# Last stage of a graph network: eleven places for the middle rows in place of five

### Which function is being tuned?

```python
h = jnp.maximum(_layernorm(x, axis=-1), 0.0)
x = x + _L0_gnn_ref(h, edge_index, edge_type_4, ...)      # relational layer
h = jnp.maximum(_layernorm(x, axis=-1), 0.0)
x = x + _L1_gnn_ref(h, edge_index, ...)                   # attention layer
# the end of _L1_gnn_ref:
combined = jnp.concatenate([fwd, bwd], axis=1)            # two attention sums, 6250 x 512
fused = combined @ W_fuse + b_fuse
mean = jnp.mean(fused, axis=0)
var = jnp.mean(jnp.square(fused - mean), axis=0)
normed = (fused - mean) * jax.lax.rsqrt(var + BN_EPS) * bn_gamma + bn_beta
return jax.nn.relu(normed)
```

### Which lines change?

The buffer `mid` gets six places in place of five, all loaded at the start of the stage. Five more places are laid over buffers of the first half: two over `comb`, loaded once all its transposes are done (`s_t`), two over `combT` and one over `wf`, loaded once all products are done (`s_f`). Groups 11 and 12 take the first two places again, after the stores of groups 0 and 1. The reciprocals `inv` move from a buffer of their own into `recs`, which an earlier stage has left.

```diff
--- before.py
+++ after.py
@@ -1422,7 +1422,7 @@
     GB = 4
     GN = GB * P
     NFULL = (NB + GB - 1) // GB
-    RING = 5
+    EARLY = 6
     sides = acc[:, 0:2 * NB * TW].rearrange("p (d w) -> p d w", d=2)
     heads = acc[:, 0:2 * NB * TW].rearrange("p (d j c) -> p d j c", d=2, c=HW)
     groups = [range(i * GB, min((i + 1) * GB, NB)) for i in range(NFULL)]
@@ -1430,22 +1430,28 @@
         wf = sb(ctx, "wfF", [P, KD, D])
         vec = sb(ctx, "vecF", [4 * KD, P])
         cols = sb(ctx, "colsF", [P, 4, KD])
-        inv = sb(ctx, "invF", [P, 2, NB * H])
+        inv = g["recs"][:, :, 0:NB * H]
         comb = sb(ctx, "combF", [P, 2 * GB, D])
         combT = sb(ctx, "combTF", [P, 2, KD, GN])
         stats = sb(ctx, "statsF", [P, KD, NFULL, 6])
         mv = sb(ctx, "mvF", [P, KD, 2])
         scale = sb(ctx, "scaleF", [P, KD])
         shift = sb(ctx, "shiftF", [P, KD])
-        mid = sb(ctx, "midF", [P, RING, GB, D])
+        mid = sb(ctx, "midF", [P, EARLY, GB, D])
         p_t = ps(ctx, "p_tF", [P, KD, 512])
         p_f = ps(ctx, "p_fF", [P, KD, 512])
         (s_vec, s_w, s_vecT, s_cols, s_inv, s_comb, s_t, s_combT, s_f, s_fused, s_stats, s_sd,
          s_chain, s_scale, s_shift, s_z, s_zT, s_y) = sems(
             ctx, "f_vec f_w f_vecT f_cols f_inv f_comb f_t f_combT f_f f_fused f_stats f_sd "
                  "f_chain f_scale f_shift f_z f_zT f_y")
-        s_mid = sems(ctx, " ".join(f"f_mid{i}" for i in range(RING)))
-        s_out = sems(ctx, " ".join(f"f_out{i}" for i in range(RING)))
+        s_mid = sems(ctx, " ".join(f"f_mid{i}" for i in range(EARLY)))
+        s_out = sems(ctx, "f_out0 f_out1 f_out_rest")
+        places = [mid[:, i] for i in range(EARLY)]
+        places += [comb[:, i * GB:(i + 1) * GB] for i in range(2)]
+        places += [combT[:, i].rearrange("p c n -> p (c n)").rearrange("p (j f) -> p j f", f=D) for i in range(2)]
+        places += [wf[:]]
+        NPLACE = len(places)
+        assert NFULL - NPLACE <= 2
         block = ctx.enter_context(nc.Block())
 
         def fused(i, f):
@@ -1468,9 +1474,15 @@
                 sp.dma_start(vec[KD * (i + 1):KD * (i + 2)], rows_of(name)).then_inc(s_vec, 16)
             sp.dma_start(wf[:], a["L1_gnn_W_fuse"].rearrange("(k p) f -> p k f", p=P)).then_inc(s_w, 16)
             for i in range(NFULL):
-                if i >= RING:
-                    sp.wait_ge(s_out[i % RING], i // RING * 16)
-                sp.dma_start(mid[:, i % RING, 0:len(groups[i])], group_rows(g["mid_rows"], i)).then_inc(s_mid[i % RING], 16)
+                if i == EARLY:
+                    sp.wait_ge(s_t, KD * NFULL)
+                if i == EARLY + 2:
+                    sp.wait_ge(s_f, KD * NFULL)
+                if i >= NPLACE:
+                    sp.wait_ge(s_out[i - NPLACE], 16)
+                if i >= EARLY:
+                    sp.wait_ge(s_mid[i % EARLY], i // EARLY * 16)
+                sp.dma_start(places[i % NPLACE][:, 0:len(groups[i])], group_rows(g["mid_rows"], i)).then_inc(s_mid[i % EARLY], 16)
 
         @block.vector
         def _(dve):
@@ -1511,8 +1523,9 @@
                 dve.wait_ge(s_zT, k + 1)
                 i, j = k // GB, k % GB
                 if j == 0:
-                    dve.wait_ge(s_mid[i % RING], i // RING * 16 + 16)
-                V.tensor_tensor(mid[:, i % RING, j], p_t[:, k % KD], mid[:, i % RING, j], ALU.add).then_inc(s_y, 1)
+                    dve.wait_ge(s_mid[i % EARLY], i // EARLY * 16 + 16)
+                at = places[i % NPLACE][:, j]
+                V.tensor_tensor(at, p_t[:, k % KD], at, ALU.add).then_inc(s_y, 1)
 
         @block.scalar
         def _(act):
@@ -1539,7 +1552,7 @@
 
             def store(i):
                 act.wait_ge(s_y, groups[i][-1] + 1)
-                act.dma_start(group_rows(a["out"], i), mid[:, i % RING, 0:len(groups[i])]).then_inc(s_out[i % RING], 16)
+                act.dma_start(group_rows(a["out"], i), places[i % NPLACE][:, 0:len(groups[i])]).then_inc(s_out[min(i, 2)], 16)
 
             for i in range(NFULL):
                 if i >= 3:
@@ -1548,8 +1561,8 @@
                     S.activation(fused(i, f), fused(i, f), ACT.Relu, scale=scale[:, f:f + 1], bias=shift[:, f:f + 1]).then_inc(s_z, 1)
             for i in range(NFULL - 3, NFULL):
                 store(i)
-            for u in range(RING):
-                act.wait_ge(s_out[u], 16 * len(range(u, NFULL, RING)))
+            for u, n in enumerate((1, 1, NFULL - 2)):
+                act.wait_ge(s_out[u], 16 * n)
 
         @block.tensor
         def _(pe):
```

### Where does the old version spend its time?

How to read it: one execution, slowest core, us unless ns; L and a number is a source line. 1 busy time by engine, 2 the same in 40 slices (tenths; PEclk the granted TensorE clock), 3 DMA queues, 4 the chain that set the end, 5 groups by cost and what they waited for, 6 DMA issues and landing times. The chain is left out here.

```text
span 5560.3 us, 91661 instructions
## 1 busy us (share of the span) xinstructions
PE 4835.6 (87%) x23609; PEld 3408.2 (61%) x23609; DVE 3977.6 (72%) x9003; ACT 1995.1 (36%) x7016; POOL 2677.0 (48%) x2794
## 2 busy tenths in 40 slices
PE   9999967888889889999997888888888878878797
PEld 4444445666666667777765666666666666656554
DVE  4988875444444456555549998999899889898943
ACT  7211110000000024444434554455445545544534
POOL 0000037777777710000007777777777777777600
PEclk9999989999999999999998999889998999999998
DMA  3322257777777831111115555555555555555713
GB/s 142 121 102 104 100 172 226 233 235 235 233 232 235 211 91 60 55 61 53 61 42 139 137 137 138 138 136 137 138 138 137 136 137 138 136 137 138 123 46 148
DMA packets 328656, 767.47 MB, mean 138 GB/s; under 512 B 64588, under 2 KB 138076, under 8 KB 321820
## 3 DMA queue, kind: packets, MB, share of 16 engines
q0 software_dynamic: 163168, 497.60, 33.3%
q1 hardware_dynamic: 130348, 174.25, 10.9%
q10 hardware_dynamic: 34704, 90.53, 4.2%
HBM read 643.30 MB, written 118.83 MB: 137 GB/s over the span
## 5 line engine op out<-in xcount | busy, mean ns | idle before, releaser
L1159 POOL DMA_INDIRECT rowsE<-gat_rows,stageE x1856 | 1787.4, 963 | 1510.4 <-ACT stageE L1197 944.3
L698 POOL DMA_INDIRECT rowsB<-rel_rows,stageB x926 | 887.7, 959 | 1081.8 <-ACT stageB L681 780.3
L1377 PE MATMUL p_sE<-rowsE,hotE 128*128 128x260 f32 x3712 | 990.7, 426 | 0.0
L1225 ACT ACTIVATE rowsE<-rowsE,weightE 128x65 f32<-128x65 f32 x3712 | 915.2, 335 | 5.9 <-issue 0.9
L1377 PEld LDWEIGHTS p_sE<-rowsE,hotE 128*128 128x128 f32 x3712 | 767.3, 212 | 134.1
L826 PE MATMUL p_sumB<-rowsB,hotB 128*128 128x256 f32 x1852 | 576.1, 393 | 188.2 <-DMA rowsB<-rel_rows,stageB 98.4
L1397 PE MATMUL p_eE<-ident,rowsE 128*8 128x128 f32 x3712 | 498.3, 293 | 252.1 <-DMA rowsE<-gat_rows,stageE 251.8
L561 PE MATMUL p_oA<-acc,hTA 128*128 128x512 f32 x1568 | 685.6, 593 | 0.2 <-DMA acc<-in_L_gnn_rel_W 0.2
L809 DVE TENSOR_TENSOR acc<-acc,p_sumB 128x513 f32 x463 | 318.9, 689 | 512.2 <-PE p_sumB L827 507.7
L1397 PEld LDWEIGHTS p_eE<-ident,rowsE 128*8 128x8 f32 x3712 | 344.8, 96 | 382.5 <-DMA rowsE<-gat_rows,stageE 288.6
L826 PEld LDWEIGHTS p_sumB<-rowsB,hotB 128*128 128x128 f32 x1852 | 335.8, 192 | 396.9 <-DVE hotB L799 194.8
(11 more groups left out here) (201 smaller groups left out, 6245.6 us busy)
## 6 DMA issues: line engine op xcount, KB each, us to landing
placeE<-local_rows SPq DMA_DIRECT2D x464, 128.0 KB
rel_rows<-acc ACTq DMA_DIRECT2D x49, 1024.0 KB, 3.9
rowsE<-gat_rows,stageE POOLq DMA_INDIRECT x1856
rowsB<-rel_rows,stageB POOLq DMA_INDIRECT x926, 3.9
gat_rows<-tableC ACTq DMA_DIRECT2D x98, 134.0 KB, 1.9
xinA<-in_x SPq DMA_DIRECT2D x49, 256.0 KB, 2.6
turned_rows<-hTA SPq DMA_DIRECT2D x49, 256.0 KB, 4.2
in_order<-turned_rows SPq DMA_DIRECT2D x49, 256.0 KB, 4.6
```

The source lines that it names most:

```text
L698: nc.gpsimd.indirect_dma_start(out=rows[u][j][:, 0:D], out_offset=None, in_=g["rel_rows"], in_offset=bass.IndirectOffsetOnAxis(ap=stage[:, ...
L1159: nc.gpsimd.indirect_dma_start(out=rows[u5][:, t], out_offset=None, in_=g["gat_rows"], in_offset=bass.IndirectOffsetOnAxis(ap=stage[:, u5, ...
L1225: S.activation(at, at, ACT.Copy, scale=weight[:, v, j, H + h:H + h + 1]).then_inc(s_msg_act, 1)
L1377: m = T.matmul(p_s[:, i, 0:TW], hot[:, v, i * SG + j], rows[w][:, i * SG + j, 0:TW], start=(j == 0), stop=(j == SG - 1))
```

### What were the times without the change?

| what | value |
|---|---|
| median of three executions | 5552.31 us (5549.87 to 5562.43) |
| the profiled execution: time, span | 5562.09 us, 5560.3 us |
| first relu of the second half starts | 5497.57 us |
| last store is issued, end of the span | 5554.3 us, 5560.3 us |
| VectorE's wait for `midF<-mid_rows`, 5497 to 5561 us | 21.3 us in 7 waits |
| chain of waits: `PE p_fF L1579`, share of the span | 3% |
| chain of waits: `DMA midF<-mid_rows`, `DMA out<-midF` | 0.4%, 0.3% |
| median time from issue to landing, 5497 to 5561 us: load, store of 1 MB | 10.6 us, 11.8 us |

### What was expected?

Transfers at 408 GB/s were taken to bound the second half: 14.16 MB in 34.7 us in place of 50 move the end from 5560.3 to about 5542 us, 18 us less. The forecast was 5535 us, with 5527 to 5545 us.

### Did it help?

New time over old: 0.9974, so close to no change.

| what | before | after |
|---|---|---|
| median | 5560.71 us (nine executions, 5549.87 to 5565.05) | 5544.72 us (nine, 5535.66 to 5551.07) |
| ratio after to before | | 0.9974, 95% interval 0.9965 to 0.9983 |
| span of the profiled execution | 5560.3 us | 5547.4 us |
| first relu of the second half starts | 5497.57 us | 5499.75 us |
| from there to the end of the span | 62.73 us | 47.65 us |

The kernel became 0.26% faster (0.17 to 0.35%). The nine executions of before include the three told of ahead of the prediction; the other six all lie above the median of those three, so the median is now 5560.71 us.

The account below looks back on a forecast made before the run.

Parts of the forecast that it names:

- the transfers bound the second half: Last stage's second half: DMA share at its full 1.05 and 408 GB/s from 5520 us, VectorE busy 2.94 of 10.
- two loads would go into the stretch of the last products and three be in at the first store: Groups 6 to 10: two loads start about 5477 us, three (3.1 MB, about 8 us) at 5494.06, before the 5504.99 store.
- 1.31 MB would stay among the stores: Second half: only the loads of groups 11 and 12 stay among the 12.85 MB of stores, in place of 7.60 MB.
- nothing would be added ahead of the second half: The path ahead of 5497 us, where the second half starts, gets nothing added.
- The feared collision of early loads with ScalarE's table load and with code loading: Rival, right before the second half: the three loads issued at 5494 us collide; time about 5566 us; slower had 0.04.
- stores by themselves run much slower: Rival, second half: stores alone run below 408 GB/s, no gain is left, time about 5566 us; slower had 0.04.
- ScalarE as a second bound of the same size: Second half: about 2.8 us a group, 13 groups from 5497.57 us end near 5533; with the rest 5541 us.
- from 5560.3 to about 5542 us, 18 us less: The kernel's end: moves from 5560.3 us before to about 5542 us after the change, 18 us less.
- sum of bytes: Second half: 14.16 MB at 408 GB/s take 34.7 us in place of 50, from about 5507 to near 5542 us.
- the term for the last stores' landing: End of the second half, after ScalarE's groups: the last stores add 5 to 6 us, giving 5541 us.
- the base of 5552.31 us: Whole kernel before: median of three executions, taken as the forecast's base; their spread was 12.6 us.

### Why was the prediction right in its mechanism and too large in its size?

**The main cause.** The kernel became faster because 6.29 MB of loads left the stretch in which stores and loads saturate the DMA engines, at 408 GB/s. From the first relu of the second half to the end the profile shows 62.73 us before and 47.65 after: 15.08 us less, where 6.29 MB at that rate are 15.4. Two runs show that it is the bytes and not the number of places. With the eleven places kept but the five loads held until the first store had landed, the time was within 0.05% of before (ratio 0.9995, interval 0.9985 to 1.0005). With the five places kept but the later loads cut to a quarter of their bytes, the ratio was 0.9975 (0.9965 to 0.9985), the change's own 0.9974. The places matter because they let the loads go earlier.

**What held.** The prediction said that the transfers bound the second half, by the DMA share of 1.05 and the 408 GB/s; that two loads would go into the stretch of the last products and three be in at the first store; that 1.31 MB would stay among the stores; and that nothing would be added ahead of the second half. The trace after shows each: 101 GB/s in the stretch that had 1, 164 GB/s and falling in the microsecond before the first store is issued, two loads issued at 5511.45 us, and 201.48 us for the stage's first half against 201.08. The feared collision of early loads with ScalarE's table load and with code loading didn't come: the table load took 1.28 us in both traces, and from 5494 to 5508 us the trace after has no packet of an instruction queue. Nor do stores by themselves run much slower: over 25 us in which 9.91 of 10.16 MB were stores the rate was 407 GB/s. ScalarE as a second bound of the same size held too: the last stores are issued by 5538.4 us, 38.6 us after the first relu, where the forecast had 37.4.

**What failed: the term "from 5560.3 to about 5542 us, 18 us less".** It measured 15.08 us. The term set a modelled end against a measured one. Its sum of bytes (34.7 us from about 5507 us) gives 5542 us after; the same sum for before (50 us from 5507) gives 5557 us, not 5560.3. Model against model the saving is 15.3 us, and that is what came: 15.08. What the sum left out was there before the change and is still there after it. One piece is the dip in the rate where the first loads join the stores: 201 GB/s for 3 us before, 249 GB/s for 5 us after, 1.5 and 1.9 us lost against 407 or 408. The other is the time at the end when the rate has fallen off: before, 105 GB/s passed from 5558 to 5559 us and the span ended at 5560.3; after, 330 from 5544 to 5545 us and the span ended at 5547.4. Counted in full-rate time, 2.0 and 2.5 us are lost there. Against them stands that the stores' bytes flow from about 8.3 us after the first relu, not 9.4 as the forecast took it. In the forecast's other sum, by ScalarE, the term for the last stores' landing was too small: 5 to 6 us were given, and the last three took 9.5, 7.9 and 9.3 us, as they queue behind bytes still to be moved. With the two remaining loads left out a 1 MB store landed in 4.4 us, and from the first relu to the end it took 42.55 us.

**What failed too: the base of 5552.31 us.** The forecast of 5535 us, with 5527 to 5545, took the median of three executions of the kernel before as its base. Nine executions gave 5560.71, and nineteen later ones 5564.43. So the measured 5544.72 us lies at the upper edge of the range, 9.7 us over the point: 8.4 are the base, and 1.3 the saving, 17.3 us by the forecast and 16.0 between the medians of nine. By the ratio the saving is 14.4 (0.26% of 5552.31; 9.4 to 19.4 by its interval). That the time came out inside the range is owed to the range's width; the point missed by its base more than by its sum. The profiles show where such a spread can arise: over five kernels with the same code ahead of the last stage, one profile of each, the stage's second half started anywhere from 5489.31 to 5501.15 us. What makes the stages ahead differ stays open.

**Two issuing engines, one set of DMA engines.** The Trainium skill, "DMA: Bandwidth & Descriptors", section "Issuing engines are not separate DMA queues", says that transfers issued from different engines run on the same 16 DMA engines and interleave. The traces agree: SyncE issues the loads and ScalarE the stores, and their sum stays at 407 to 408 GB/s. With the five loads held until the first store had landed, the two queues shared 23 us evenly, 5507 to 5530 us (queue, packets, MB, share; q1 has the loads, q10 the stores):

```profile
q1 hardware_dynamic: 2357, 4.66, 52.4%
q10 hardware_dynamic: 2336, 4.65, 52.1%
```

There the two stores from `comb` took 21.5 us in the median to land, where with no load among them full stores took 4.3 to 5.4.

### What carries over to other kernels?

Where a stretch has its transfers at a steady limit, count the bytes in it: what is moved ahead of the stretch is worth its bytes at that rate, and more buffers are worth only what they let start earlier. Buffers that an earlier phase has finished with are places for that, if its last reader ends before the saturated stretch begins. When the sum is a model, subtract it from the same model of the kernel before, not from the measured end; and judge a change of a few tenths of a per cent by its own stretch of the trace, since the stages ahead of it can drift by nearly as much (here, in five profiles, the last stage's second half started up to 11.8 us apart, beside a gain of 15.1).

### What did the runs show of the hardware that was not expected?

When loads join a saturated stream of stores, the rate drops for some microseconds and then recovers to 407 or 408 GB/s. Before: 201 GB/s over 3 us (5511 to 5514). With the change: 249 over 5 us (5513 to 5518). With the five loads held until the first store had landed, one microsecond fell to 96 GB/s at a DMA share of 0.94, so the engines counted as busy and moved little. With the five places and the later loads cut to a quarter of their bytes, the dip is one microsecond long. The windows of these two (stretch, length, busy time of PE, PEld, DVE, ACT and POOL, clock, DMA share, GB/s):

```profile
5503.00:5504.00 1.00, 0.41 (x4) 0.41 (x5) 0.94 (x2) 1.00 (x2) 0.00 (x0) 1.00 0.94 96
5507.00:5508.00 1.00, 0.23 (x2) 0.23 (x3) 1.00 (x2) 1.00 (x3) 0.00 (x0) 1.00 0.88 186
```

In the long dips it is mostly loads that move. With the change, from 5513 to 5518 us, the loads (q1) have 71.4% of the engines' time and the stores (q10) 19.6%, where the 4 us before had moved 1.62 MB of stores (queue, packets, MB, share):

```profile
q1 hardware_dynamic: 469, 0.96, 71.4%
q10 hardware_dynamic: 155, 0.28, 19.6%
```

A load's packet takes 0.12 us there (71.4% of 16 engines' 5 us over 469 packets), against 0.08 in the 23 us of even sharing. In the kernel before the shares are 63.5 and 28.0%, and with the five loads held, from 5502 to 5507 us, 71.4 and 25.8%; in the dip of one microsecond the stores kept 66.5%. In the run that left out the last two loads, none joined the stores, and there was no such dip. What makes it was not tried.
